# An attention and mixture-of-experts layer on one core: five static pages a list, page numbers at the slot's end, loads by first use, and the last tile routed from transposed x

**Trace summary.** How to read it: one execution, slowest core, us unless ns; L and a number is a source line. 1 busy time by engine, 2 the same in 40 slices (tenths; PEclk the granted TensorE clock), 3 DMA queues, 4 the chain that set the end, 5 groups by cost and what they waited for, 6 DMA issues and landing times.

```text
span 262.7 us, 5125 instructions
## 1 busy us (share of the span) xinstructions
PE 220.6 (84%) x1543; PEld 185.1 (70%) x1543; DVE 161.0 (61%) x508; ACT 96.0 (37%) x241; POOL 136.9 (52%) x235
## 2 busy tenths in 40 slices
PE   7958999999889998889899697798959798846394
PEld 3837888798878888779888476586737686625283
DVE  2799678888878889888885556176613242230261
ACT  3113566655546556555444220223213232210022
POOL 1440221435645556545586742088888888885000
PEclk9999999999889999999999979799997999999689
DMA  5989999999511022112121321567677511200996
GB/s 168 368 242 218 288 309 326 406 429 412 224 44 41 20 83 85 63 46 75 60 103 60 122 83 49 156 196 233 200 207 218 166 67 37 92 15 3 364 383 208
DMA packets 20314, 45.12 MB, mean 172 GB/s; under 512 B 5283, under 2 KB 13989, under 8 KB 19112
## 3 DMA queue, kind: packets, MB, share of 16 engines
q1 hardware_dynamic: 12624, 27.76, 33.2%
q0 software_dynamic: 5664, 13.03, 13.4%
q10 hardware_dynamic: 2000, 4.01, 4.3%
HBM read 23.22 MB, written 46.29 MB: 265 GB/s over the span
## 4 chain that ended last, share of the span: by engine, by line
PE 66%; DMA 10%; DVE 7%; issue 7%; POOL 4%; SPq 2%; ACT 1%; POOLq 0%; DVEq 0%; ACTq 0%
PE O L923 12%; PE B L882 6%; PE T L845 6%; PE T L1101 5%; PE B L1101 5%; PE S L845 5%; PE S L894 4%; PE A L1101 4%; PE B L996 4%; PE O L1101 4%; PE A L845 3%; DMA lists<-padblock,run_i 3%; DMA ebias<-in_ebias 2%; DVE rowmax L691 2%; DMA wr<-y 2%
## 5 line engine op out<-in xcount | busy, mean ns | idle before, releaser
L547 POOL DMA_INDIRECT lists<-urow,pos x32 | 32.8, 1026 | 41.2 <-PE S L894 31.2
L494 ACT ACTIVATE uTl<-S 128x256 f32<-128x256 f32 x47 | 17.7, 384 | 59.5 <-PE S L845 50.0
L422 ACT ACTIVATE pT<-T 128x512 f32<-128x512 f32 (+1 forms) x48 | 25.3, 526 | 28.3 <-PE T L845 26.3
L923 PEld LDWEIGHTS O<-vfront,pT 128*128 128x128 f32 x256 | 29.9, 192 | 0.3 <-DVE logits L714 0.3
L923 PE MATMUL O<-vfront,pT 128*128 128x34 f32 x256 | 30.1, 273 | 0.0
L845 PE MATMUL T<-const,s_sb 128*128 128x128 f32 (+1 forms) x160 | 25.9, 276 | 3.9 <-DVE s_sb L706 3.1
L691 DVE TENSOR_REDUCE rowmax<-S 128x16 f32<-128x1232 f32 x16 | 23.1, 1442 | 9.3 <-PE S L894 8.1
L448 ACT ACTIVATE urow<-x,shift,rstds 128x256 f32<-128x256 f32 x32 | 19.0, 595 | 13.8 <-POOL shift L561 13.5
L845 PEld LDWEIGHTS T<-const,s_sb 128*128 128x128 f32 (+1 forms) x160 | 19.6, 141 | 6.3 <-issue 4.5
L882 PE MATMUL B<-xT,wqc 128*128 128x128 f32 x128 | 18.3, 286 | 6.5 <-issue 5.0
L590 POOL DMA_INDIRECT y<-yrow,padblock x16 | 15.6, 976 | 12.6 <-DVE yrow L823 10.0
(11 more groups left out here) (203 smaller groups left out, 469.8 us busy)
## 6 DMA issues: line engine op xcount, KB each, us to landing
lists<-padblock SPq DMA_DIRECT2D x3, 2056.0 KB, 19.7
padblock<-lists SPq DMA_DIRECT2D x32, 128.5 KB
wr<-in_wrT SPq DMA_DIRECT2D x1, 4096.0 KB
br<-in_br SPq DMA_DIRECT2D x1, 2048.0 KB
wr<-y SPq DMA_DIRECT2D x4, 512.0 KB, 8.4
wr<-y ACTq DMA_DIRECT2D x4, 512.0 KB, 8.7
urow<-lists SPq DMA_DIRECT2D x15, 128.5 KB
x<-in_x SPq DMA_DIRECT2D x1, 1024.0 KB, 27.7
```

Source lines behind the costliest of these rows:

```text
L422: nc.scalar.activation(pT[t % 2][0:rows, c0:c1, :], T[0:rows, 0:c1 - c0, :], ACT.Exp).then_inc(p_ready, 1)
L494: nc.scalar.activation(uTl[k % NU][:, :, :], flips[k % 4][:, 0:D].rearrange("p (c n) -> p c n", c=DC), ACT.Copy).then_inc(lT_ready, 1)
L547: nc.gpsimd.indirect_dma_start(out=lists, out_offset=bass.IndirectOffsetOnAxis(ap=pos[:, t, c:c + 1], axis=0), in_=urow[t % NR][c][:, :], ...
L923: last = M(to, pT[t % 2][0:v.shape[0], c, :], v.rearrange("p h j -> p (h j)"), start=(c == 0), stop=(c == CH - 1), skip_group_check=True)
```

**Old kernel.**

| | us |
|---|---|
| median of 3 runs | 264.41 (262.88 to 266.91) |
| the profiled execution, its time | 264.64 |
| its span, first to last instruction | 262.70 |
| attention slots, from PE's first transposes | 17.66 to about 143.5 |
| list stage, first list load to last scatter | 163 to 242 |

**Task.**

```python
x = x + xattn(layernorm(x), ctx, ctx, lens)        # 16 heads of 16, 77 keys, masked by length
u = layernorm(x)
s = softmax(u @ centroids.T + expert_biases)       # 16 experts
topk_vals, topk_idx = top_k(s, 2)
routed = sum over the two of topk_vals * (u @ Wr[e].T + br[e])
shared = (u @ Ws summed over 2 + sum(bs)) / 2
x = x + u + routed + shared
```

**Patch.**

- **Static pages:** `REACH` goes from 3 to 5: SP writes five static pages of all lists instead of three, and POOL's `pad_page` runs for tiles 1 to 11 instead of 1 to 13. A scatter waits for the pad of four tiles before, not two, and pads are counted on four semaphores. The first two pages have their own semaphore; `scatter_rows(0)` waits for these alone, `scatter_rows(2)` for the rest.
- **Prologue:** POOL clears `padblock` in four pieces as its first larger work, before `center`; SP no longer waits for POOL's other prologue work before the pages. `wq` goes ahead of `ctx` on SP's queue and `lens` ahead of `const` on ACT's. The wait for `rest` and `ebias` moves behind slot 0 of DVE, `shared_weights` (L680 to L685) from slot 0 to slot 1, the statistics of tile 2 behind the first `s_sb`, the value projection of batch 1 into two pieces. One of three warm-up products is halved.
- **Page numbers:** L758 to L760 move from ahead of L765 to the end of DVE's slot, `pad_page` one slot later on POOL.
- **The last tile:** PE multiplies `center` with the centroids once (`centc`). The logits of tile 15 come from x itself, transposed on PE: x times centred centroids, multiplied by 1/sigma on DVE with the bias in the same instruction. `scatter_rows(12)` and `scatter_rows(13)` go ahead of `scale_second` of their slots on POOL; ACT copies and makes the second rows of tile 14 ahead of the copy for the last output product. PE's order of the end is new: `rank(14)` straight behind the output product, `shared(0)` between the transposes of x and the logits, `shared(3)` and the transpose of the normalised tile 15 behind the count.

```diff
@@ -41,7 +41,8 @@
-REACH = 3
+REACH = 5
+INFLIGHT = 4
...
@@ -348,8 +360,8 @@
+            load(wq[:, :, :], wq_in.rearrange("(c p) n -> p c n", p=P), "wq")
...
-            load(wq[:, :, :], wq_in.rearrange("(c p) n -> p c n", p=P), "wq")
...
@@ -363,12 +375,12 @@
-            sp.wait_ge(pool_set, 3)
-            sp.dma_start(lists[DUMMY:DUMMY + P, :], padblock[:, 0, :]).then_inc(filled, 16)
+            sp.wait_ge(pool_set, 2)
...
-                             padblock[:, :, :].rearrange("p r w -> p (r w)")).then_inc(filled, 16)
+                             padblock[:, :, :].rearrange("p r w -> p (r w)")).then_inc(filled[int(page_of >= 2)], 16)
+            sp.dma_start(lists[DUMMY:DUMMY + P, :], padblock[:, 0, :]).then_inc(filled[1], 16)
...
@@ -397,8 +409,8 @@
+            act.dma_start(lens[:, :], lens_in.rearrange("(o b) -> o b", o=1).to_broadcast([P, BATCH])).then_inc(arrived["len"], 16)
...
-            act.dma_start(lens[:, :], lens_in.rearrange("(o b) -> o b", o=1).to_broadcast([P, BATCH])).then_inc(arrived["len"], 16)
...
@@ -456,6 +468,14 @@
                     exps(s, 0)
+                t = s - 2
+                if s == TILES:
+                    act.wait_ge(centc_psum, 1)
+                    nc.scalar.activation(centc[:, :, :], idle_bank[:, 0:DC * EXPERTS].rearrange("p (c e) -> p c e", c=DC),
+                                         ACT.Copy).then_inc(centc_ready, 1)
+                    act.wait_ge(uT_psum, t + 1)
+                    nc.scalar.activation(uT[t][:, :, :], u_bank(t), ACT.Copy).then_inc(uT_ready, 1)
+                    row(t, 1).then_inc(row1_ready, 1)
                 t = s - 1
...
@@ -511,6 +536,9 @@
+            for j in range(0, RUN, 4):
+                nc.gpsimd.memset(padblock[:, j:j + 4, 0:D], 0.0)
+            nc.gpsimd.memset(padblock[:, :, D:ROW].bitcast(i32), PADROW).then_inc(pool_set, 1)
...
@@ -526,8 +554,6 @@
-            nc.gpsimd.memset(padblock[:, :, 0:D], 0.0)
...
@@ -536,9 +562,11 @@
-                    pool.wait_ge(filled, 16 * (1 + REACH))
+                    pool.wait_ge(filled[0], 16 * 2)
+                if t == 2:
+                    pool.wait_ge(filled[1], 16 * (REACH - 2 + 1))
...
-                    pool.wait_ge(padded[(t - REACH) % 2], 16 * ((t - REACH) // 2 + 1))
+                    pool.wait_ge(padded[(t - REACH) % INFLIGHT], 16 * ((t - REACH) // INFLIGHT + 1))
...
@@ -558,13 +586,15 @@
...
+                if t < TILES - 1:
+                    nc.gpsimd.tensor_scalar(shift2[:, t:t + 1], mvs[:, t, 0, 0:1], rstds[:, t, 0:1], -1.0,
+                                            ALU.mult, ALU.mult).then_inc(norm2_ready, 1)
+                for of in {TILES - 2: (t, t + 1), TILES - 1: ()}.get(t, (t,)):
+                    for c in range(TOPK):
+                        if of >= NR:
+                            pool.wait_ge(scattered[TOPK * (of % NR) + c], 16 * (of // NR))
+                        last = nc.gpsimd.tensor_copy(urow[of % NR][c][:, D:ROW].bitcast(i32), ids[:, of, c:c + 1])
+                    last.then_inc(id_ready, 1)
...
@@ -573,17 +603,17 @@
                     in_=padblock[:, :, :].rearrange("p r w -> p (r w)"), in_offset=None,
...
             for s in range(TILES + 3):
-                if s == TILES:
+                if 1 <= s - 4 <= TILES - REACH:
+                    pad_page(s - 4)
+                if TILES - 1 <= s <= TILES:
                     scatter_rows(s - 3, s)
...
                     scale_second(s - 1)
-                if is_tile(s - 3) and s != TILES:
+                if is_tile(s - 3) and not TILES - 1 <= s <= TILES:
                     scatter_rows(s - 3, s)
-                if 1 <= s - 3 <= TILES - REACH:
-                    pad_page(s - 3)
...
@@ -711,7 +740,23 @@
-                V.tensor_tensor(logits[:, t, :], O[:, 0:EXPERTS], ebias[:, :], ALU.add).then_inc(r_taken, 1)
+                if t == TILES - 1:
+                    dve.wait_ge(rstds_ready, t + 1)
+                    V.scalar_tensor_tensor(out=logits[:, t, :], in0=O[:, 0:EXPERTS], scalar=rstds[:, t, 0:1], in1=ebias[:, :],
+                                           op0=ALU.mult, op1=ALU.add).then_inc(r_taken, 1)
+                    V.tensor_scalar(shift2[:, t:t + 1], mvs[:, t, 0, 0:1], rstds[:, t, 0:1], -1.0,
+                                    ALU.mult, ALU.mult).then_inc(norm2_ready, 1)
+                else:
+                    V.tensor_tensor(logits[:, t, :], route_bank(t), ebias[:, :], ALU.add).then_inc(r_taken, 1)
+            def choose(t):
+                dve.wait_ge(r_taken, t + 1)
+                link(V.max(top8[:, t, :], logits[:, t, :]))
+                link(V.max_index(idx8[:, :], top8[:, t, :], logits[:, t, :]))
+                link(V.tensor_tensor(onehot[:, :, :], cst("expert").unsqueeze(1).to_broadcast([P, TOPK, EXPERTS]),
+                                     idx8[:, 0:TOPK].unsqueeze(2).to_broadcast([P, TOPK, EXPERTS]), ALU.is_equal))
+                V.tensor_tensor(chosen[:, :], onehot[:, 0, :], onehot[:, 1, :], ALU.add).then_inc(chosen_ready, 1)
...
@@ -753,12 +794,9 @@
-                    if opens:
...
+                if s == TILES:
+                    take_logits(s - 2)
+                    choose(s - 2)
...
@@ -770,21 +808,28 @@
-                if is_tile(t) and not TILES - 2 <= s < TILES:
+                if is_tile(t) and not TILES - 2 <= s <= TILES:
...
-                if is_tile(t):
...
+                if is_tile(t) and s != TILES:
+                    choose(t)
+                t = s - 3
+                if 1 <= t <= TILES - REACH:
+                    dve.wait_ge(reached_ready, t)
+                    link(V.tensor_scalar(page[:, t:t + 1], reached[:, :], EIGHTS, EIGHTS, ALU.add, ALU.subtract))
+                    link(V.tensor_scalar(dropped[:, :], page[:, t - 1:t], page[:, t:t + 1], BEYOND, ALU.is_equal, ALU.mult))
+                    V.scalar_tensor_tensor(out=run_i[:, t:t + 1], in0=page[:, t:t + 1], scalar=cst("run"), in1=dropped[:, :],
+                                           op0=ALU.add, op1=ALU.add).then_inc(run_ready, 1)
...
+                    ln1(2, mv1[:, 2, :])
...
+                    value_block(1)
+                    dve.wait_ge(arrived["rest"], 16)
+                    dve.wait_ge(arrived["ebias"], 16)
+                if s == 1:
...
@@ -845,8 +890,8 @@
-            for _ in range(3):
-                M(T[:, :, :].rearrange("p a n -> p (a n)"), warm[:, 0:P], warm[:, :], start=True, stop=True)
+            for n in (512, 512, 256):
+                M(T[:, :, :].rearrange("p a n -> p (a n)")[:, 0:n], warm[:, 0:P], warm[:, 0:n], start=True, stop=True)
...
@@ -995,8 +1042,12 @@
                     last.then_inc(out_psum, 1)
+                if s == 0:
+                    project_front(1)
                 if is_tile(s):
                     transpose_scores(s, 2)
+                if s == 0:
+                    project_rest(1)
                 t = s - 2
...
@@ -1011,6 +1062,12 @@
                     queries(n)
+                elif s == TILES - 1:
+                    for to in range(DC):
+                        for c in range(DC):
+                            last = M(idle_bank[:, to * EXPERTS:(to + 1) * EXPERTS], center[:, int(c != to), :], cent[:, c, :],
+                                     start=(c == 0), stop=(c == DC - 1))
+                    last.then_inc(centc_psum, 1)
                 else:
...
@@ -1036,46 +1093,43 @@
-            def route(t):
-                pe.wait_ge(uT_ready, t + 1)
-                if t == TILES - 1:
-                    pe.wait_ge(r_taken, t)
-                for c in range(DC):
-                    last = M(O[:, 0:EXPERTS], uT[t][:, c, :], cent[:, c, :], start=(c == 0), stop=(c == DC - 1))
-                last.then_inc(r_psum, 1)
...
+            pe.wait_ge(centc_ready, 1)
...
-            pe.wait_ge(wsr_ready, 1)
-            pe.wait_ge(uT_ready, t - 1)
-            shared(0, (0,))
+            pe.wait_ge(uT_ready, t)
+            for c in range(DC):
+                last = M(route_bank(t - 1), uT[t - 1][:, c, :], cent[:, c, :], start=(c == 0), stop=(c == DC - 1))
+            last.then_inc(r_psum, 1)
...
-            route(t - 1)
-            shared(0, (1,))
+            pe.wait_ge(wsr_ready, 1)
+            rank(t - 1)
+            pe.wait_ge(out_taken, TILES)
+            for c in range(DC):
+                last = transpose(spare[:, c, :], x[:, t, c * P:(c + 1) * P])
+            last.then_inc(lastT_psum, 1)
+            shared(0)
+            pe.wait_ge(lastT_ready, 1)
+            for c in range(DC):
+                last = M(route_bank(t), lastT[:, c, :], centc[:, c, :], start=(c == 0), stop=(c == DC - 1))
+            last.then_inc(r_psum, 1)
...
-            rank(t - 1)
-            shared(2, (0,))
-            transpose_u(t)
-            shared(2, (1,))
-            route(t)
-            shared(3)
+            shared(2)
...
-            pe.wait_ge(out_taken, TILES)
...
-            pe.wait_ge(uT_ready, TILES)
+            shared(3)
```

(38 more changed lines are left out.)

48 lines of the change are left out of this document (19 added, 29 removed).

**Predicted.** PE was taken to bound the attention slots, DVE close behind, and POOL the list stage. From 264.64 us, prologue -1.9, page numbers -5.5, two pages +2.2 and end -4.3 gave -9.5: 255.1 us, range 251.0 to 262.0.

**Effect.** The edit saved 4.1% of the run time.

The changed kernel takes 252.94 us, median of 4 runs (252.26 to 254.70), against 264.46 for the kernel before beside it (262.88 to 266.91). The ratio is 0.959, 95% interval 0.952 to 0.967: 4.1% faster. The profiled execution took 253.09 us, its span is 251.3.

A forecast was written before the change was run, and what follows sets the result against it.

The forecast's parts named there:

- Prologue, -1.9: Start of the kernel: 2.66 us gained by the earlier maximum and clearing, 0.8 lost by moving `shared_weights`.
- `shared_weights`, +0.8: DVE, slot 1: the moved 2.23 us step sticks out past DVE's 1.27 wait, costing 0.8 us, between 0.3 and 1.0.
- Page numbers, -5.5: Slots 4 to 13: PE's wait ahead of the queries all but goes, 0.55 us in each of ten slots.
- Two pages, +2.2 in slot 5: SP's queue: two added static pages delay the load of x past the 57.8 that is free, costing 2.2 us.
- the load lands at 60.0: Load of x for tiles 8 to 15: from 48.2, 14.3 us later for two pages, 2.5 earlier by the head start.
- all engines stop: Slot 5: behind ACT's wait for x stand exponentials, copied queries and normalised rows, so every engine stands.
- the head start, 2.5: SP's queue, 16 to 24 us: without SP's wait for POOL the queue no longer runs dry, returning 2.5 us.
- rival 1: The two added pages cost nothing, as the load of x is there by 57.8: 252.9 us, chance 0.15.
- The end, -4.3: Last scores to first `y` scatter: PE's list wait 2.6, slow first product 1.2 and one transpose 0.5 go.
- PE is free at 162.6, as before: End of the kernel: PE's count comes 1.5 us earlier, but nine shared tiles and a transpose then take 9.35.
- Rivals 2, 4 and 5: Pages at their own slow rate, 262.5 (0.10); slots not shortened, 259.1 (0.10); load of x later still, 266.7 (0.04).
- Rival 3: The end gives little, through POOL and ACT reorderings or PE's shared tiles: -1 there, 258.4 us, chance 0.11.

The follow-up runs named there:

- late_clear: The changed kernel with POOL's clearing of `padblock` put back behind its copies as one step, SP waiting for it: 256.19 us, ratio 0.979 to the kernel before.
- split_w: The changed kernel with `wr` and `br` loaded only after the first pad landed, and the first two `shared_weights` steps in slot 0: 251.95 us.
- numbers_first: The changed kernel with DVE's three page-number steps put back between the places and the sum with x: 257.15 us, ratio 0.980 to the kernel before.
- pages3: The changed kernel with three static pages in place of five, all else kept: 252.66 us, ratio 0.968 to the kernel before.
- before_pages5: The kernel before with five static pages in place of three, nothing else: 265.79 us, ratio 1.017 to the kernel before.
- x_ahead: The changed kernel with the loads of x and its transpose for tiles 8 to 15 issued ahead of the static pages: 255.98 us.
- weights_late: The changed kernel with SP's loads of `wr` and `br` issued only once the first pad has landed: 251.08 us.
- first_pad_empty: The changed kernel with five static pages, but page numbers, pads and waits reckoned with four, so the first pad writes nothing: 251.56 us.
- after_again: The changed kernel run once more, unaltered, as the measure for three runs beside it: 253.78 us.
- old_route_w: The changed kernel with the last tile's logits made the old way, from its normalised row; no late weight loads: 255.31 us, ratio 0.968 to the kernel before.

**Why the prediction was right, and where it was not.**

The forecast was 255.1, the time is 252.9: right in sign, inside the range, 2.2 us too high. By its terms:

**Prologue, -1.9: measured -3.4.** First transposes came 2.90 earlier, 2.66 forecast; the rest is the first scores, which start 0.23 earlier (10.65 against 10.88), a term that I had put at 0. The clearing's 1.95 is shown by late_clear. Slot 0 takes 7.03 where it took 7.86, 0.83 that I had put at "0, up to 0.6 gained". A wait of PE in slot 0 is gone, from the timeline of the kernel before:

```profile
22.16 0.40 PE L845 MATMUL T<-const,s_sb 128*104 128x128 f32 x2 [0.78 <-ACT pT L422]
```

Which edit took it away no run tells by itself; the first piece of batch 1's value projection now stands between two groups of transposes there. `shared_weights`, +0.8: split_w gives back 0.59, and slot 2 is 0.35 longer than before.

**Page numbers, -5.5: right.** Ten slots by 0.57 are -5.7, and numbers_first undoes them.

**Two pages, +2.2 in slot 5: the size was near, the step was wrong.** What failed is "the load lands at 60.0" and, with it, "all engines stop". It landed at 56.3. The price of the two pages was about right: 13.6 us between pages3 and the changed kernel, 12.2 between the kernel before (48.2) and before_pages5 (25.61 + 34.8 = 60.4), against 14.3. The term that was too small is the head start, 2.5: with three pages the load landed at 42.7 and not at 48.2, 5.5 earlier, as SP issued it 7 us sooner. The wait of 1.71 lay within ACT's slack, as rival 1 had it; x_ahead removes the wait and gains nothing. In late_clear and split_w, where ACT waited 3.68 and 3.04, slot 5 grew to 8.18 and 7.54. SBUF — State Buffer of the Trainium skill, The DMA setup-cost knee, gave an estimate of 9.7 us for the two pages; the traces, with 12.2 and 13.6, do not agree. That the landing it gives, 55.4, is nearer to 56.3 than mine comes from two errors that cancel.

The pages' cost came by a path that I had in one clause only ("the first pads now go out while this queue is still full"): the scatter at 61.13 lands late, and the reuse of its rows costs 0.77 and 0.87 in slots 8 and 9, 1.6 in all. pages3, weights_late and first_pad_empty show it. It does not show in the sum of the slots, because slots 6 and 7 before had run 1.6 longer (8.96 and 8.60) at a granted clock of 0.61 from 70 to 74 us. Two things of equal size cancelled: the forecast had neither.

**The end, -4.3: measured -3.2, and its causes only partly.** That a pad no longer stands ahead of the last scatter is right: before_pages5 shortens the end by 5.7 without any of the other edits, though part of that is the clock (1.00 over its end, 0.92 before). But five pages are not what it takes: in pages3 the pad comes only 1.8 late, and its end is that of after_again at the same mean clock (38.23 and 38.25, both 0.87). The new routing, by which I had the logits come 2.1 earlier, shows 1.0 to 1.7 at a like clock (old_route_w), which single traces do not prove. Either of the two edits takes most of PE's 2.60 for the lists away: 0.26 is left in before_pages5 and 0.69 in pages3, so their gains need not add up; how far they do is not shown. Of the 4.3, 1.2 was the slow first product, and that was the clock: it ran at 0.50 before. The step "PE is free at 162.6, as before" assumed a full clock. All twelve traces of the changed kernel and its variants have a window of 8 us at a clock of 0.84 or less between 128 and 152 us, and their ends spread from 35.8 to 38.3 us. With the new routing they take 35.8 to 36.4 at a mean clock of 0.90 or 0.91 and 36.4 to 38.3 at 0.82 to 0.87.

**Rivals.** Rival 1 (252.9) came out to the tenth, by luck: slot 5 as it said, but a cost of 1.6 elsewhere and 1.5 more from the prologue. Rivals 2, 4 and 5 fell: x landed at 56.3, the slots shortened in full. Rival 3 has a part of the truth, 1.1 us.

**What to carry to other kernels.**

When writes are added to a queue, follow each buffer that a transfer beside them must release, and not only the loads behind them in the queue: here the price was a scatter's row buffer reused four tiles later. Two edits that take away the same wait need not add up, so price each with the other in place. Before two single traces are compared stage by stage, lay the granted clock of the stage beside each: here it hid 1 to 2 us of an edit's worth. And before a semaphore's count is raised by more transfers, ask who waits for all of it and needs only the first.

**What the runs showed of the chip that I had not expected.**

- After a wait of PE of some 2.4 to 2.9 us the granted clock fell: to 0.69 in the window behind the 2.44 in late_clear, to 0.60 from 16 to 24 us in before_pages5 behind 2.88, to 0.79 in x_ahead behind 2.87. The kernel before stood 3.15 us at the same place and kept 1.00 from 15 to 27 us, so the wait alone doesn't decide it. Such a stretch cost 1.2 us in slot 0 of late_clear.
- Low stretches also come without a long wait of PE: numbers_first had slots 5 and 6 at 9.22 and 9.06 us instead of 8.0 (0.71 from 56 to 64 us) behind waits of 0.6, the changed kernel 0.50 from 135.5 to 140.5 behind one of 0.84. Their place moves from one kernel to the next, and they made stages 1.2 to 2.8 us longer. What starts them stays open.
- One scatter of 128 rows took 13.95 us from issue to landing beside a full set of DMA engines (share 1.01), another 15.27 in x_ahead, and 2.43 at the end of the lists.
